# A graph layer and a mixture of experts on one core: the slot table and the edge counts rebuilt with fewer instructions, the counted matrix turned later, the last expert rows stored in thirds

**Profile.** The page is one execution under the profiler, slowest core; times in us unless marked ns, Lnnn a source line. Parts: engine busy times, 40 slices in busy tenths (PEclk is TensorE's granted clock), DMA queues, the critical chain, the costliest instruction groups (busy, mean ns, idle before and its releaser), DMA issues.

```text
span 1132.3 us, 21749 instructions
## 1 busy us (share of the span) xinstructions
PE 1006.7 (89%) x8213; PEld 648.0 (57%) x8213; DVE 723.2 (64%) x1647; ACT 206.0 (18%) x304; POOL 405.8 (36%) x451
## 2 busy tenths in 40 slices
PE   1367899999999999999995699999995999997998
PEld 0356566666666666666545466656553444444887
DVE  8887677767676767767506899988535534202564
ACT  4710001101010101100004122222332111001431
POOL 2366575666656566656300533322105200000000
PEclk9987999999999999999995799999997999998999
DMA  8699888888788888888406355556536120003310
GB/s 217 236 370 395 278 276 274 270 272 289 252 261 275 257 273 283 271 274 265 148 19 191 110 165 173 178 174 189 170 101 190 56 75 0 1 0 101 120 56 37
DMA packets 74044, 213.49 MB, mean 189 GB/s; under 512 B 10838, under 2 KB 23666, under 8 KB 73950
## 3 DMA queue, kind: packets, MB, share of 16 engines
q0 software_dynamic: 31536, 143.41, 39.1%
q1 hardware_dynamic: 39405, 63.66, 17.4%
q10 hardware_dynamic: 3008, 5.13, 1.2%
HBM read 190.27 MB, written 21.89 MB: 187 GB/s over the span
## 4 chain that ended last, share of the span: by engine, by line
PE 68%; DMA 11%; issue 9%; DVE 7%; POOL 2%; DVEq 1%; ACT 1%; SPq 0%; ACTq 0%; POOLq 0%
PE ps L757 18%; DMA mid<-xs_d,src_i 9%; PE ps L737 9%; PE ps L994 8%; PE ps L900 5%; PE ps L887 5%; PE ps L1020 4%; PE ps L1035 4%; PE ps L963 3%; PE ps L970 3%; PE ps L740 2%; PE ps L739 2%; POOL mid L413 1%; PE ps L868 1%; DVE cnt L1560 1%
## 5 line engine op out<-in xcount | busy, mean ns | idle before, releaser
L413 POOL DMA_INDIRECT mid<-xs_d,src_i x324 | 318.4, 983 | 230.0 <-PE ps L740 129.8
L757 PE MATMUL ps<-big 128*128 128x512 f32 (+1 forms) x640 | 295.5, 606 | 1.7 <-DVE big L1230 1.7
L737 PE MATMUL ps<-cb,mid 128*128 128x112 bf16 x2592 | 220.2, 215 | 33.4 <-DMA mid<-xs_d,src_i 19.8
L1228 DVE TENSOR_TENSOR big<-ps,big 128x224 f32 x324 | 126.7, 391 | 133.5 <-PE ps L740 94.4
L737 PEld LDWEIGHTS ps<-cb,mid 128*128 128x128 bf16 x2592 | 165.8, 97 | 77.3 <-issue 43.1
L739 PE MATMUL ps<-cb,mid 128*128 128x56 bf16 x1296 | 207.1, 192 | 0.0
L740 PE MATMUL ps<-cb,mid 128*128 128x56 bf16 x1296 | 205.1, 189 | 0.0
L757 PEld LDWEIGHTS ps<-big 128*128 128x128 f32 (+1 forms) x640 | 115.0, 189 | 122.0 <-issue 120.1
L1230 DVE TENSOR_TENSOR big<-ps,big 128x224 f32 x324 | 127.0, 392 | 11.1
L740 PEld LDWEIGHTS ps<-cb,mid 128*128 128x128 bf16 x1296 | 129.8, 100 | 0.0
L739 PEld LDWEIGHTS ps<-cb,mid 128*128 128x128 bf16 x1296 | 128.7, 99 | 0.0
(11 more groups left out here) (223 smaller groups left out, 1066.5 us busy)
## 6 DMA issues: line engine op xcount, KB each, us to landing
mid<-in_f_w SPq DMA_DIRECT2D x48, 512.0 KB, 5.1
ye_d<-mid SPq DMA_DIRECT2D x16, 624.0 KB
big<-in_bases SPq DMA_DIRECT2D x8, 1024.0 KB, 12.9
mid<-xs_d,src_i POOLq DMA_INDIRECT x324
big<-et_d SPq DMA_DIRECT2D x12, 216.0 KB, 6.2
mid<-in_x SPq DMA_DIRECT2D x3, 768.0 KB, 10.0
big<-in_x SPq DMA_DIRECT2D x9, 256.0 KB, 5.8
x_d<-big ACTq DMA_DIRECT2D x9, 256.0 KB, 4.4
```

Source lines behind the costliest of these rows:

```text
L413: pool.indirect_dma_start(xg[:, j].rearrange("p s f -> p (s f)"), None, xs_d, bass.IndirectOffsetOnAxis(rows_of[:, j:j + 1], 0)).then_inc( ...
L737: MM(wide.rearrange("p (c m) -> p c m", c=2), xg[:, j, s, f * P:(f + 1) * P], cb[:, h, 0:2, j].rearrange("p c b w -> p c (b w)"), start=s ...
L757: ins = MM(bank[0:rows(t), :], slot3(t)[:, k * NBASE + base, 0:rows(t)], bases_s[base][:, k, :], start=base + k == 0, stop=base == NBASE - ...
L1228: V.tensor_tensor(a, both[:, 0], a, ALU.add).then_inc(S["half_done"], 1)
```

**Old kernel.**

| what | value |
|---|---|
| median of 3 runs | 1132.03 us (1130.47 to 1135.6) |
| the profiled execution, its time and its span | 1133.85 us, 1132.3 us |
| TensorE busy | 1006.7 us, 89% |
| VectorE busy | 723.2 us, 64% |
| ScalarE, GpSimd busy | 206.0 and 405.8 us |
| mean granted TensorE clock | 0.958 |

**Reference program.**

```python
x = x + rgcn(ln(x))      # 41250 edges, 32 relations made of 8 bases: sum over edges of w * h_rel[type, src] at dst
x = x + moe0(ln(x))      # top-2 of 16 experts by a gate, capacity 312 rows each, relu(x w1) w2
x = x + sage(ln(x))      # ln(x) @ wc + (A @ (ln(x) @ wn)) / row counts + bias
x = x + moe1(ln(x))      # first 512 rows, 8 experts, top-2 given as an input, gelu
```

**Patch.** It has these parts. `N_AHEAD` goes from 6 to 3: expert 0 has no counts beside it, expert 1 has three, and three blocks are left for `down` of expert 12. The TensorE branch over extra counting rounds moves behind that. The 30 turns now stand behind expert 14 (16) and expert 15 (14); the last 14 are all copied out by ScalarE, and VectorE sums `nT` ahead of its first turn. `tokens` does both parts with one matmul of 32 columns (60 in all) and VectorE adds the two halves. `picks` reads a bf16 row of slot numbers less 156, and adds 156 ahead of the comparison. The operands of the counts are made behind the token table. A joined key (source part times 16 plus window column, far off if the column is outside the window) lets `build_n` make `lside` with one comparison against 0 to 159. The y rows of experts 14 and 15 are stored in three DMAs each. `norm3(0)` moves ahead of `combine(1)`.

```diff
-N_AHEAD = 6
+N_AHEAD = 3
-TURN = [0, 4, 8, 14, 3 * NT]
+TURN = [0, 0, 0, 16, 3 * NT]
+def turned_by_act(n):
+    return n % 2 == 1 or n >= TURN[3]
...
             for h in range(2):
-                expert_io(EX0 - 2 + h, h, False)
+                e = EX0 - 2 + h
+                for s in range(3):
+                    sp.wait_ge(S["y_out"], 3 * e + s + 1)
+                    sp.dma_start(ye_d[e * CAP + s * ST:e * CAP + (s + 1) * ST, :], ysb[:, h, s]).then_inc(S[f"y_st{h}"], 16)
...
                     for s in range(3):
-                        for c in range(2):
-                            ins = MM(ps[7][0:ST, s * EX0:(s + 1) * EX0], pick[:, k, t, s * ST:(s + 1) * ST], ids[:, k, t, c],
-                                     start=k + t + s + c == 0, stop=k == 1 and t == NT - 1 and c == 1, skip_group_check=True)
+                        ins = MM(ps[7][0:ST, s * 2 * EX0:(s + 1) * 2 * EX0], pick[:, k, t, s * ST:(s + 1) * ST],
+                                 ids[:, k, t].rearrange("p c e -> p (c e)"),
+                                 start=k + t + s == 0, stop=k == 1 and t == NT - 1, skip_group_check=True)
...
-            for h in range(2):
-                for s in range(3):
-                    slot_tile(h, h, s, 16)
-                    counts(3 * h + s, (h + s) % 2)
-                if h == 0:
-                    up(0, 0, 16, None)
-
-            up(1, 1, 16, 1)
-            counts(N_AHEAD, 0)
+            for s in range(3):
+                slot_tile(0, 0, s, 16)
+            up(0, 0, 16, None)
+            for s in range(3):
+                slot_tile(1, 1, s, 16)
+                counts(s, s % 2)
+            up(1, 1, 16, 1, N_AHEAD)
             down(0, 0, 16, True, True, N_AHEAD + 1)
...
-                down(e, h, 16 * (e // 2 + 1), e + 2 < EX0, False)
+                down(e, h, 16 * (e // 2 + 1), e + 2 < EX0, False, NB - 3 if e == EXC else None, (NB - 3) % 2)
                 if e == EXC:
+                    extra_counts()
+                if e == EXC + 2:
                     pe.wait_ge(S["n_ready"], 1)
...
+            link(V.tensor_scalar(slot_h[:], iota_w[:], -float(CAP // 2), None, ALU.add))
+            link(V.tensor_scalar(s_[:, 15, :], iota[:, 0:NT], float(P), part[:, 0:1], ALU.mult, ALU.add))
+            link(V.tensor_scalar(s_[:, 15, :], s_[:, 15, :], float(N), None, ALU.is_lt))
+            link(V.tensor_single_scalar(s_[:, 13, :], iota[:, 0:NT], float(P), ALU.mult))
+            extra = window_rounds(dve, 0)
             tile_bias(NT - 1)
...
-                    V.tensor_scalar(pick[:, k, t, :], iota_w[:], sm(pos)[:, t:t + 1], None, ALU.is_equal).then_inc(S["picked"], 1)
+                    V.tensor_scalar(pick[:, k, t, :], slot_h[:], float(CAP // 2), sm(pos)[:, t:t + 1], ALU.add, ALU.is_equal).then_inc(S["picked"], 1)
...
-            V.tensor_copy(tok_i[:], ps[7][0:ST, 0:3 * EX0].rearrange("p (s e) -> p s e", s=3)).then_inc(S["tokens_ready"], 1)
+            tok = ps[7][0:ST, 0:6 * EX0].rearrange("p (s c e) -> p c s e", s=3, c=2)
+            link(V.tensor_copy(tok_f, tok[:, 0]))
+            V.tensor_tensor(tok_i[:], tok[:, 1], tok_f, ALU.add).then_inc(S["tokens_ready"], 1)
+            count_operands()
...
+            def combined_keys(done):
+
+                done(V.scalar_tensor_tensor(out=key[:, 0:NCH], in0=uhi[:, 0:NCH], scalar=float(WINN), in1=reln[:, 0:NCH], op0=ALU.mult, op1=ALU.add))
+                done(V.tensor_scalar(outside, reln[:, 0:NCH], 0.0, None, ALU.is_lt))
+                done(V.scalar_tensor_tensor(out=outside, in0=reln[:, 0:NCH], scalar=float(WINN), in1=outside, op0=ALU.is_ge, op1=ALU.add))
+                done(V.scalar_tensor_tensor(out=key[:, 0:NCH], in0=outside, scalar=FAR, in1=key[:, 0:NCH], op0=ALU.mult, op1=ALU.add))
...
-                V.tensor_tensor(ohw[:, h], reln[:, at].unsqueeze(2).to_broadcast([P, BCH, WINN]), ioW, ALU.is_equal)
-                V.tensor_tensor(ohu[:, h], uhi[:, at].unsqueeze(2).to_broadcast([P, BCH, UH]), ioU, ALU.is_equal).then_inc(S["n_oh"], 1)
                 V.tensor_tensor(rside[:, h], ulo[:, at].unsqueeze(2).to_broadcast([P, BCH, P]), ioP, ALU.is_equal)
-                dve.wait_ge(S["n_oh"], n + 1)
-                V.tensor_tensor(lside[:, h], ohw[:, h].unsqueeze(2).to_broadcast([P, BCH, UH, WINN]),
-                                ohu[:, h].unsqueeze(3).to_broadcast([P, BCH, UH, WINN]), ALU.mult).then_inc(S["n_c"], 1)
+                V.tensor_tensor(lside[:, h], key[:, at].unsqueeze(2).to_broadcast([P, BCH, UH * WINN]), ioK, ALU.is_equal).then_inc(S["n_c"], 1)
...
-            for n in range(0, TURN[1], 2):
-                adjacency(n)
             link(V.tensor_reduce(cnt[:], nT[:, :, 0:N], AX.X, ALU.add))
             link(V.reciprocal(rcnt[:], cnt[:]))
-            for n in range(TURN[1], 3 * NT, 2):
-                adjacency(n)
+            for n in range(3 * NT):
+                if not turned_by_act(n):
+                    adjacency(n)
...
                 combine(t)
-                if t:
+                if t == 0:
+                    norm3(0)
+                elif t >= 2:
                     norm3(t - 1)
```

More of the change, by code:

```diff
@@ L54, with turns_seen @@
 ds = bass.ds
-assert N_AHEAD + N_PER * EXC == NB and EXC % 2 == 0 and N_PER == 4 and N_AHEAD % 2 == 0
-TURN = [0, 4, 8, 14, 3 * NT]
+assert N_AHEAD + N_PER * EXC + 3 == NB and EXC % 2 == 0 and N_PER == 4 and N_AHEAD == 3
+TURN = [0, 0, 0, 16, 3 * NT]
+def turned_by_act(n):
+    return n % 2 == 1 or n >= TURN[3]
+def turns_seen(n):
+    return sum(turned_by_act(m) == turned_by_act(n) for m in range(n + 1))
 TBANK = [1, 4, 5]
@@ L237, in build @@
         slot_i = sb("slot_i", [P, 2, NT], i32)
+        slot_h = sb("slot_h", [P, CAP], bf16)
+        tok_f = big[0:ST, 34000:34000 + 3 * EX0].rearrange("p (s e) -> p s e", s=3)
         tok_i = sb("tok_i", [ST, 3, EX0], i32)
@@ L356, in _ @@
                 for h in range(2):
-                    expert_io(i * 2 + h, h, True)
+                    expert_io(i * 2 + h, h)
             sp.wait_ge(S["up"], EX0)
@@ L868, in counts @@
                         ins = MM(ps[1 + 3 * q][:, 0:160], rside[:, h, q * GRP + j, :],
-                                 lside[:, h, q * GRP + j].rearrange("p u w -> p (u w)"), start=j == 0, stop=j == GRP - 1)
+                                 lside[:, h, q * GRP + j], start=j == 0, stop=j == GRP - 1)
                     ins.then_inc(S["n_mm"], 1)
@@ L890, in up, with down @@
                     elif beside is not None:
-                        counts(beside, 0)
-            def down(e, h, loaded, ahead, first, beside=None):
+                        counts(beside, N_AHEAD % 2)
+            def down(e, h, loaded, ahead, first, beside=None, odd=(N_AHEAD + 1) % 2):
                 pe.wait_ge(S[f"w2_in{h}"], loaded)
@@ L904, in down @@
                     if beside is not None:
[L905 to L915 removed]
+                        counts(beside + s, (odd + s) % 2)
+            for s in range(3):
[5 more added lines that the diff above has]
+            up(1, 1, 16, 1, N_AHEAD)
             down(0, 0, 16, True, True, N_AHEAD + 1)
@@ L926, in _, with extra_counts @@
             rounds = window_rounds(pe, 1)
-            with pe.If(rounds > 1):
-                with pe.Fori(1, rounds) as r:
-                    with pe.Fori(0, NB // 2) as i:
-                        for h in range(2):
-                            counts(r * NB + i * 2 + h, h, r)
-            pe.end_ifs()
+            def extra_counts():
+                with pe.If(rounds > 1):
+                    with pe.Fori(1, rounds) as r:
+                        with pe.Fori(0, NB // 2) as i:
+                            for h in range(2):
+                                counts(r * NB + i * 2 + h, h, r)
+                pe.end_ifs()
             def turn(n):
@@ L1329, in _ @@
             tile_normed(NT - 1)
-            extra = window_rounds(dve, 0)
             with dve.If(extra > 0):
@@ L1404, in bc, with count_operands @@
                 return a.unsqueeze(2).to_broadcast([P, NT, EX0])
+            def count_operands():
+                link(V.memset(reln[:, NCH:TCOL], 0.0))
+                link(V.tensor_tensor(relf, dstf[:, 0:NCH].rearrange("p (g c) -> p g c", c=GRP), base3[:].unsqueeze(2).to_broadcast([P, NCH // GRP, GRP]), ALU.subtract))
+                link(V.tensor_single_scalar(usrc, src_i[:, 0:TCOL], P - 1, ALU.bitwise_and))
+                link(V.tensor_single_scalar(hsrc, src_i[:, 0:TCOL], 7, ALU.logical_shift_right))
+                link(V.tensor_copy(ulo[:], usrc))
+                link(V.tensor_copy(uhi[:], hsrc))
             link(V.tensor_scalar(G(3), iota[:, 0:EX0].unsqueeze(1).to_broadcast([P, NT, EX0]), -1.0, float(EX0), ALU.mult, ALU.add))
-            link(V.tensor_scalar(sm(15), iota[:, 0:NT], float(P), part[:, 0:1], ALU.mult, ALU.add))
-            link(V.tensor_scalar(sm(15), sm(15), float(N), None, ALU.is_lt))
-            link(V.tensor_single_scalar(sm(13), iota[:, 0:NT], float(P), ALU.mult))
```

(2 more changed lines are left out.)

44 lines of the change are left out of this document (19 added, 25 removed).

**Forecast.** Limits after layer 1: linked VectorE instructions and small matmuls, then TensorE in the experts, then store, gather, combine, norm. Terms -10.3 - 1.3 - 0.2 - 2.2 = -14.0 gave 1119.85, or 1118 us at the median; range 1110 to 1126.

**Outcome.** Change in run time: -1.1%.

The changed kernel takes 1120.84 us in the median of four runs (1116.66 to 1123.49), against 1131.55 for the kernel before in its four. The ratio is 0.9888 with a 95% interval of 0.9858 to 0.9919: 11 us less, and clear of no change. The forecast was 1118 with a range of 1110 to 1126. The profiled execution has a span of 1119.7 us, 12.6 under the span before, where the sum of steps said 14.0.

What follows compares the result with a forecast made beforehand.

Steps and rivals of the forecast that it cites:

- Preparation off the routing: Between the layers: moving VectorE's preparation away starts L1414 sooner, -2.8 us (bounds -2.0 and -3.1); TensorE's branch is late next.
- Token table: Between the layers: 60 matmuls at the old 0.088 us each and faster bf16 picks, -4.9 us (bounds +0.3 and -5.0).
- Expert 0 without counts: First gather's issue to `up` of expert 0: 11.4 us becomes 7.5, plus 0.3 for the x1 load; -3.6 (bounds -2.0, -3.9).
- A colder `up`: `up` of expert 0 runs at a lower clock with less work ahead: +1.2 us (bounds 0 and +3.2).
- Operands behind the table: Counts' operands made after the token table cost nothing, with 5 us of cover; 4.1 lost without cover; expert 1's waits -0.2.
- Steady experts: Shorter `build_n` gives about 0.3 us slack per block, covering part of the table-load stalls: -1.3 us (bounds 0 and -2.1).
- Experts 12 to 15: Moved counts cost +1.8 us, the 2.26 wait and its clock drop go, turns add; sum -0.2 (bounds -1.5 and +2).
- Store in thirds: After the last expert: the final store on the chain falls from 4.80 us to at most 2.4; -2.2 (bounds 0, -2.6).
- Rival A: Start of the experts: `up` fully at the lower clock, slow picks, no steady-expert gain; 4.4 us worse, 1122.5; chance 0.17.
- D: Gain given back: expert 0's gathers wait for the x1 load, experts 12 to 15 wait anew; 1127 to 1131; chance 0.06.
- B: After the last expert: ScalarE's 14 copies at some 1.0 us each make it the tail; +5 us, 1123; chance 0.06.
- C: In the experts: joined `lside` comparison is slow and VectorE becomes the bound; 1152 at double the time; chance 0.05.

Runs made afterwards that it cites:

- run with operands first: The changed kernel with the six instructions for the counts' operands back ahead of the routing; first mask matmul 9.76 us after the last tile's sum, against 8.5.
- the three kernels alike: The changed kernel rerun unedited, with one store each for experts 14 and 15, and with last turns and `norm3(0)` undone; `up` to `down` of expert 0 17.4 to 18.6 us.
- the run with the old order: The changed kernel with a block of counts behind each of the six first `slot_tile`s again; ratio 0.9924 to the kernel before, first gather to `down` 31.65 us.
- a kernel with the banks and the moved x1 load: The changed kernel with expert 0's transposes in three PSUM banks, expert 1's in two, and x1 loaded behind `up` of expert 0; median 1120.58 us, ratio 0.9867.
- the last run with extra matmuls: The changed kernel with more transpose banks, x1 loaded behind `up` of expert 0, and 24 matmuls behind the token table; ratio 0.9863, first gather to `down` 25.20 us.

**Why the prediction was right, and which steps were off.**

Taken by the ledger, with what each step had said:

1. *Preparation off the routing*, -2.8: the stretch shrank by 3.2, and the place that is late next was the one named, TensorE's branch, 0.97 us of it on the chain. Right. The 0.1 beyond its bound is the branch, which ended 8.5 us after the last tile's sum where it was 9.1 before; later traces have 8.2 to 9.1. The run with operands first shows that their part at this mark is one microsecond, and none of it is seen at `down` of expert 0.
2. *Token table*, -4.9: -5.1, and -4.4 to -5.1 by the other traces with fast picks. Right in both halves. 60 matmuls of 32 columns took 5.60, 0.09 each as before, and picks went below TensorE's pace, 2.20 us for ten. The run with f32 picks put the second half at 1.1 to 1.8, of which a part comes back at the gathers. A pick took 295 ns from the bf16 row for 378 from f32; what the second operation costs no run separates.
3. *Expert 0 without counts*, -3.6: only -1.7, and -0.7 to -2.1 in the three kernels alike. **With step 4 this is what failed most**: from the first gather to `down` of expert 0, -2.6 was forecast and +1.2 came, so the stretch grew. "lands 3.5 after that as the first did" was 4.70 here and up to 5.74, because the load of x1 runs into it (3.40 to 3.65 with the load out of the way), where I gave 0.3. And the sum took the third gather and one transpose, while the three groups wait for each other through one PSUM bank. With three banks 1.7 of it comes back, 1.4 counted from the gather's issue. With the load out of the way as well, nothing more does: the third piece's transposes began 6.7 us after the first issue, where the sum had 6.0.
4. *A colder `up`*, +1.2: +1.4 for expert 0 (0.3 to 1.7 over all traces), and that is as said. But the clock fell a second time in expert 1, +1.7, which no step had. It did so with the old order of the counts too, so leaving them out is not shown to be its cause. The change's cost between `up` and `down` of expert 0 was 3.0 where I had 1.0. The two low stretches are not alike: ahead of `up` of expert 0 the granted clock was 0.50 over the three groups of transposes, while ahead of `up` of expert 1 it was 1.00 and fell to 0.50 only 0.2 us into it.
5. *Operands behind the table*, nothing, "with 5 us of cover": right with this order, and the run with the old order shows the cover gone, at 3.42 us of waiting.
6. *Steady experts*, -1.3: -3.4, beyond the bound of -2.1. Of it 0.55 is TensorE's idle time ahead of `up` of expert 13, 0.90 before with the branch over extra counting rounds in it and 0.35 now; as much as 0.35 stands ahead of expert 14's `up` instead, in the next row. The other 2.8 are stalls covered. Before, the `up`s that began at 734.85, 748.36 and 787.93 were followed by the next only after 13.51, 14.06 and 14.07, where 12.75 is the pitch: 3.4 in all with the 0.55 in it, where the prediction had read 2.1 from them. The kind was right (stalls covered, pitch unchanged), the size too small: undone, it costs 4.0.
7. *Experts 12 to 15*, -0.2: +0.3, with that 0.35 in it. Right; the wait of 2.26 is gone, and `up` of expert 15 took 4.44 at a granted clock of 1.00, where it had 0.76 before.
8. *Store in thirds*, -2.2: 2.3 from the store, 2.48 for 4.80, as said. Against the kernel before the row shows 1.9, since its first gather took only 3.7 to the first `combine`, where 4.37 and 5.40 were on the chains of the changed kernel and of the run with one store. Why gathers differ by so much is open.
9. *Last turns, `norm3(0)`*, nothing: 0.4 lost by the one trace with them undone. Right within that.

`down` of expert 0 came 7.1 sooner by the ledger instead of 10.3, and 6.4 to 6.9 in the three kernels alike; the later steps gave 1.3 more than said, and the last 1.4 us (the two rows behind tile 1's transposes) were in no step. Errors of both signs thus met in a total near the forecast, and that part is luck. One of the prediction's own signs of being wrong shows this: `down` of expert 0 was to move by at least 7 and to stand at about 640. It stands at 644.09, which is 6.2 sooner from the span's start.

Rival A was half true: a colder start, though not all at the lower level (7.03 and not 8.8), but fast picks. Of D the first condition came, gathers beside the load of x1, and cost 1 to 2 us and not half the gain. B and C did not come: ScalarE ended 3 us ahead of the first root, `lside` took 1152 ns.

What stays open is when the clock falls. With extra work ahead of the gathers it was 1.00 over the transposes of expert 0, where the other traces have 0.50, and it fell again to 0.50 in `up`; why expert 1 escaped once (2.31 at 1.00), and in the one trace of the kernel before (the same), is not settled. That a kernel with the banks and the moved x1 load is faster is shown in its stretch, and not in its total.

**What to carry to other kernels.**

Halving a stage's instructions pays where that stage ends the chain; elsewhere it pays only as slack, and slack is worth just the stalls that it covers. When work is taken out from between waits, ask what the waits then meet: here a bulk load that had ended in time before, one PSUM bank, and a lower granted clock (0.63 over `up` of expert 0, 0.78 before) took back more than the step gave: its stretch grew by 1.2 us, where it was to shrink by 2.6. A step that comes later or sooner also meets other transfers: the slow picks paid 1.1 us or more and got a part of it back at the gathers. Read a step's worth at a mark far enough behind it. If a final transfer stands on the chain, cut it so that only its last piece does (2.48 us for 4.80 here).

**What the runs showed of the hardware that I had not expected.**

- In the last run with extra matmuls, 24 of 312 bf16 columns (4.95 us) stood ahead of three spaced groups of transposes. A group took 0.58 us at a granted clock of 1.00, where the kernel without them had 0.95 to 0.96 at 0.50. Yet `up` right behind took 6.13 us at 0.72, and 6.03 at 0.73 without them: the clock was 1.00 from 617.5 to 624.1 and 0.50 from 624.2 to 627.5, 0.9 us into `up`.
- In the changed kernel the granted clock was 1.00 from 632.6 to 637.7 with TensorE 63% busy, and 0.50 from 637.9, 0.2 us into the dense work of expert 1.
- An indirect gather of 104 rows took 3.4 to 3.65 us from issue to use in the five traces where the load of x1 (2.6 MB) was elsewhere or had all but ended (DMA share in the half microsecond behind the issue 0.00 to 0.31), and 3.97 to 5.74 in the nine where it was still moving (0.98 to 1.10).
- The first eight products of layer 3, behind idle time, took 4.60 to 6.16 us in 14 traces at a granted clock of 0.78 to 0.58, the eight behind them always 3.60 at 1.00.
- In the changed kernel VectorE stood idle seven times for 0.96 to 1.76 us between 640 and 800 us with nothing to wait for in the records. In front of each stands a table load of its sequencer (L1224) that took 2.5 to 3.3 us, where the median load there took 0.53.
